# A three-stage transformer kernel: up weights rounded one block sooner, three WKV units moved ahead, ScalarE scales the quantised weights

## The chip, the cores and the metric

One core of a Trainium2 chip runs the whole program in one launch. The metric is device time in microseconds (us), the median of several runs. TensorE does the matmuls, VectorE (DVE), ScalarE (ACT) and GpSimd (POOL) the rest, SyncE (SP) issues most of the transfers. Each engine runs its own list of instructions in order, and semaphores tie the lists together.

## The reference

Two layers are computed on x (4 x 512 tokens of 512 channels):

```python
x = x + moe_ffn(bi_wkv(x, k, k, w0, u0, cond))      # layer 0
x = x + bitlinear_ffn(bi_wkv(x, k, k, w1, u1, cond))   # layer 1

def bi_wkv(r, k, v, w, u, time_emb):
    ek = exp(min(k, 30)); ekv = ek * v               # scanned along time, forward and backward, with a decay a channel
    euk = exp(min(u + k, 30))
    num = nf + nb - ekv + euk * v
    den = df + db - ek + euk
    return sigmoid(r) * (num / max(den, 1e-8)) * (0.8 + 0.2 * tf)

moe_ffn: 16 experts of inner width 352, each token goes to its best two, plus a shared SwiGLU of width 704
bitlinear_ffn: weights rounded to -1, 0, 1 by their mean, activations to 8 bits, silu, gelu, layer norm between
```

In both layers k and v of the WKV are the side input, and in layer 1 everything but sigmoid(r) can be had before layer 0 is finished: num / den depends on the side input alone. The kernel calls this quotient `ratio`, and works it out in 16 units (4 batches x 4 groups of 128 channels, 512 steps of time each).

## The kernel before

The program is three blocks one after the other, with a barrier of all engines between them.

**First stage** (0 to 365 us): the WKV of layer 0 on VectorE and GpSimd, the shared expert on TensorE for one batch behind, and the routing of tokens. Products in float32 precision are made of three matmuls on high and low parts (`fp32r`): ScalarE copies the high part, GpSimd or VectorE subtracts it to get the low part. In the stage's tail the last batch (b = 3) is left: VectorE does `choose()`, `hidden(3, 0)`, `place_rows()` (slots of tokens, lists of experts by block, the scale of the quantised weights) and then `hidden(3, 1)` to `hidden(3, 5)` (L745). ScalarE does `tanh` (L497), then `evict` of batch 2, then in turn `tanh(3, f)` and `h_hi(3, f)` (L596). GpSimd issues the 32 indirect DMAs that scatter tokens to `xslots` (L426), with `h_lo(3, f)` (L406) between them; 11 of them stand behind `h_lo(3, 5)`. TensorE's down products (L795) of batch 3 want all six low parts. `y_out` on SP stores the results.

**Expert stage** (365 to 781 us): 47 blocks of 128 rows, sorted by expert. Per block i TensorE turns the rows of block i+1 (L1195), multiplies by the up weights (`up`, L1213, 24 matmuls), turns the hidden rows of block i-1 (`turn_h`, L1203) and multiplies by the down weights for block i-2 (`down`, L1224). ScalarE's list in block i is: high part of the rows of block i+1 (`a_hi`, L1021), tanh (L1057), copy of the turned hidden rows (`b_hi`, L1027), eviction of block i-2 (`evict`, L1035), and `split_up`: where block i is the first of its expert (`more[i]`), it rounds the up weights of the *next* expert chunk by chunk (`wuh`, four chunks, L1040), and GpSimd subtracts (`wul`, L1003). `wuh`, `wul` and `wd` have two buffers by expert number, `rawu` (the raw weights) has one, so SP loads a chunk of it (L940) as soon as GpSimd has done the one before (`pool_lo`). SP's list in block i: rows of block i+3, store of block i-3, every third block a load of k and of a piece of quantised weights, `down_weights` of block i-2 (L947) and `up_weights` of block i+1, each under an If.

Beside this, every three blocks VectorE does one WKV unit of layer 1 and a piece (1 of 16) of the quantised weights. By `part` = i % 3: part 0 finishes the last unit's ratio (L1122), multiplies (L1132) and scans (L1118, four); part 1 joins the scans (L1136), scales the piece (L1140), multiplies and adds (L1158, L1161), takes a maximum (L1163); part 2 rounds the piece (L1143), clips k for the next unit (L1112, L1113) and takes a reciprocal (L1166). In each block it also does the low part of the next rows (`a_lo`, L1092) first, and the two hidden operations (L1097, L1102). ScalarE does the exponentials (L1013, L1015) and `ternary` (L1071) in part 2, and waits for the rounded piece ahead of tanh (L1053). Blocks 0 to 5 are written out, 6 to 41 are a loop of six blocks, 42 to 46 are written out.

**Third stage** (781 to 1076 us): sums, layer 1 from `ratio` and the quantised weights. The diff does not touch it.

## Time and profile before

| | us |
|---|---|
| median of 3 runs | 1079.27 (1076.93 to 1082.23) |
| the profiled execution | 1077.55 |
| its span from the first to the last instruction | 1075.8 |
| PE, DVE, ACT, POOL busy | 805.2, 866.0, 500.8, 391.7 |
| mean granted TensorE clock | 0.913 |

A row of the timeline gives start, duration, engine, line and operation, output and inputs, a count where like instructions were merged, and in brackets the time that the engine stood idle before it and what released it. Durations that the profile calls PE's are pipelined: the distance between starts is what counts.

### The profile page before, as it was taken

Reading aid. Unit: us, or ns where it says so; the run is one execution under the profiler, and the core shown is the slowest. Engines: PE = TensorE matmul, PEld = TensorE weight load, DVE = VectorE, ACT = ScalarE, POOL = GpSimd, SP = SyncE. Lnnn points to the kernel's source line nnn. Section 1 sums busy time; section 2 is a strip of 40 time slices with the busy share of each in tenths; the row PEclk is TensorE's granted clock in tenths of the full one; section 3 lists DMA queues with packets and bytes.
Section 4 is the critical chain, followed back from the end, with each engine's and each line's share of the span. In section 5 each row is a group of like instructions: output and inputs, shape, how many; then the busy total and the mean of one; then the engine's idle time right before and its main releaser. Section 6 shows DMA issues by size and latency. Waiting matters only on the chain. (4 is left out here: it accounts for less than half of the span.)

```text
span 1075.8 us, 14832 instructions
## 1 busy us (share of the span) xinstructions
PE 805.2 (75%) x3807; PEld 571.3 (53%) x3808; DVE 866.0 (80%) x932; ACT 500.8 (47%) x810; POOL 391.7 (36%) x304
## 2 busy tenths in 40 slices
PE   1027859798998689979979888999806667767774
PEld 1025647576776477757757666868503333333332
DVE  7998969999842089987979868989726999999885
ACT  3334633323212243443344342543316789888884
POOL 3863323444238460235053250430063454442111
PEclk9999869989899889989989998999956899999998
DMA  4328734320024765557545546473184443341111
GB/s 123 103 64 274 254 108 147 120 106 30 1 98 157 256 208 172 174 164 221 191 151 193 183 153 208 148 227 126 48 268 107 107 108 98 88 99 30 40 40 39
DMA packets 66241, 146.00 MB, mean 136 GB/s; under 512 B 7731, under 2 KB 7731, under 8 KB 65907
## 3 DMA queue, kind: packets, MB, share of 16 engines
q1 hardware_dynamic: 54422, 112.68, 31.9%
q0 software_dynamic: 9728, 25.17, 9.4%
q10 hardware_dynamic: 2016, 7.34, 2.0%
q8 instruction: 23, 0.38, 0.2%
q14 instruction: 52, 0.43, 0.1%
HBM read 103.75 MB, written 41.42 MB: 135 GB/s over the span
## 5 line engine op out<-in xcount | busy, mean ns | idle before, releaser
L1003 POOL TENSOR_TENSOR wul<-rawu,wuh 128x704 f32 (+1 forms) x64 | 116.7, 1853 | 239.7 <-ACT wuh L1040 239.7
L1213 PE MATMUL ps<-wuh,ah 128*128 x376 | 134.7, 358 | 29.4 <-POOL wul L1003 27.8
L1224 PE MATMUL ps_o<-wd,bh 128*128 (+1 forms) x282 | 132.3, 605 | 6.5 <-DMA wd<-w 3.9
L1213 PE MATMUL ps<-wuh,al 128*128 x376 | 127.6, 339 | 0.0
L1213 PE MATMUL ps<-wul,ah 128*128 x376 | 127.4, 339 | 0.0
L777 PE MATMUL ps_u<-xh,s13h 128*128 128x512 f32 (+1 forms) x192 | 84.2, 439 | 40.4 <-DVE hf L613 19.6
L1540 PE MATMUL ps_i<-wq,xqT 128*128 128x512 bf16 x256 | 71.1, 441 | 33.9 <-DVE pre L1487 32.8
L1213 PEld LDWEIGHTS ps<-wuh,ah 128*128 128x128 f32 x376 | 76.4, 203 | 37.3 <-issue 37.0
L777 PE MATMUL ps_u<-xl,s13h 128*128 128x512 f32 (+1 forms) x192 | 80.8, 421 | 0.0
L777 PE MATMUL ps_u<-xh,s13l 128*128 128x512 f32 (+1 forms) x192 | 80.2, 418 | 0.0
L1224 PEld LDWEIGHTS ps_o<-wd,bh 128*128 128x128 f32 (+1 forms) x282 | 50.6, 194 | 54.7 <-issue 54.7
L1057 ACT ACTIVATE gatev<-ps 128x352 f32<-128x352 f32 x47 | 21.7, 463 | 118.9 <-PE ps L1213 75.9
L1213 PEld LDWEIGHTS ps<-wul,ah 128*128 128x128 f32 x376 | 76.8, 204 | 0.2 <-issue 0.2
L1213 PEld LDWEIGHTS ps<-wuh,al 128*128 128x128 f32 x376 | 76.1, 202 | 0.0
L1583 PE MATMUL ps_z<-wq,hqT 128*128 128x512 bf16 x256 | 62.8, 402 | 13.6 <-ACT hqT L1377 13.6
L777 PEld LDWEIGHTS ps_u<-xh,s13h 128*128 128x128 f32 (+1 forms) x192 | 38.1, 199 | 55.7 <-DVE hf L613 36.9
L1035 ACT ACTIVATE y_sb<-ps_o 128x512 f32<-128x512 f32 x47 | 28.1, 598 | 84.9 <-PE ps_o L1224 84.2
L1540 PEld LDWEIGHTS ps_i<-wq,xqT 128*128 128x128 bf16 x256 | 27.1, 110 | 73.0 <-issue 53.0
L1092 DVE TENSOR_TENSOR al<-ps_x,ah 128x512 fp32r<-128x512 f32 x47 | 31.8, 677 | 38.5 <-ACT ah L1021 38.4
L406 POOL TENSOR_TENSOR hl<-hf,hh 128x512 fp32r<-128x512 f32 (+1 forms) x24 | 33.1, 1385 | 73.8 <-ACT hh L504 73.7
L757 PE MATMUL ps_t<-ident,mixed 128*128 128x128 f32 x64 | 11.9, 317 | 63.4 <-DVE mixed L217 63.4
L1351 POOL TENSOR_TENSOR rstd<-msv,half 128x1 f32<-128x1 f32 x16 | 13.9, 869 | 110.8 <-ACT msv L1402 110.8
(222 smaller groups left out, 2127.7 us busy)
## 6 DMA issues: line engine op xcount, KB each, us to landing
rawu<-w SPq DMA_DIRECT2D x64, 352.0 KB, 3.4
rows_in<-xslots SPq DMA_DIRECT2D x47, 256.0 KB, 3.5
yslots<-y_sb SPq DMA_DIRECT2D x47, 256.0 KB, 3.2
xslots<-zero SPq DMA_DIRECT2D x9, 1280.0 KB, 6.2
k_in<-kT SPq DMA_DIRECT2D x32, 256.0 KB, 3.9
wd<-w SPq DMA_DIRECT2D x32, 256.0 KB, 3.0
piece<-wp SPq DMA_DIRECT2D x16, 512.0 KB, 5.7
raw<-wp ACTq DMA_DIRECT2D x14, 512.0 KB, 3.8
```

Source lines behind the costliest of these rows:

```text
L406: pool.tensor_tensor(hl[0:r, f], hf[0:r, f % 2], f32(hh[0:r, f]), ALU.subtract).then_inc(s["h_lo"], 1)
L757: last = pe.transpose(ps_t[:, t], m[:, t * P:(t + 1) * P], ident[:])
L777: last = pe.matmul(ps_u[0:r, f % 2, w], l_, r_[:, b % 2, c], start=(c == 0 and i == 0), stop=(c == CK - 1 and i == 2))
L1003: pool.tensor_tensor(buffer(wul, n, j), rawu[:, j], f32(buffer(wuh, n, j)), ALU.subtract).then_inc(s["pool_lo"], 1)
L1035: act.activation(y_sb[:, p], ps_o[:], ACT.Copy).then_inc(s["y_evicted"], 1)
L1057: act.activation(gatev[:], ps_1[:, p, 0:F], ACT.Tanh, scale=0.5).then_inc(s["tanh"], 1)
L1092: dve.tensor_tensor(al[:, p], ps_x[:], f32(ah[:, p]), ALU.subtract).then_inc(s["a_lo"], 1)
L1213: last = pe.matmul(ps[:, p, 0:F], l_[:, p, c], r_, start=(c == 0 and k == 0), stop=(c == CK - 1 and k == 2))
L1224: last = pe.matmul(ps_o[:], bh[0:r, p, f], buffer(wd, n, f)[0:r], start=f == 0, stop=f == FT - 1)
L1351: pool.tensor_tensor(col(rstd, t), col(msv, t), half[:, 0:1], ALU.pow).then_inc(s["rstd"], 1)
L1540: pe.matmul(ps_i[:, n * C:(n + 1) * C], xqT[:, t % 2, c], w1q[:, 2 * c + n // 2, (n % 2) * C:(n % 2 + 1) * C], start=c == 0, stop=False)
L1583: last = pe.matmul(ps_z[:], hqT[:, k], w2q[:, k // 2, (k % 2) * C:(k % 2 + 1) * C], start=k == 0, stop=k == IK - 1)
```

## The change

Three things are changed. (1) `split_up` for the expert behind block i+1 is done in block i, ahead of the eviction, where block i+1 is the first of its expert (in block 0 both that of block 0 and that of block 1); SP loads the raw weights one block sooner and GpSimd's loop is shifted to match. (2) Units 0 to 2 of layer 1's WKV are computed in the tail of the first stage (`early_units`), in buffers of the first WKV; the expert stage does the other 13, so its last eight blocks have none, and the loop ends at block 35. (3) The piece of quantised weights is scaled and offset by ScalarE in part 0 (`scaled`), clipped by VectorE in part 1 in one operation in place of two, and ScalarE's wait for it is moved behind the eviction.

```diff
+        EARLY = 3
+        decay1 = decay[:, 1].rearrange("p b c -> p (b c)")
+        out1 = unit_out[:].rearrange("p b c -> p (b c)")
+        u1 = unit_u[:].rearrange("p b c -> p (b c)")
+        def early_units(s, bufs, ps_d):
+            k_in, ev, uv, fw, bw = bufs[0], bufs[2][:, 0], bufs[3][:, 0], bufs[4], bufs[5]
+            def load_k1(sp, u):
+                if u >= 2:
+                    sp.wait_ge(s["l1_uv"], u - 1)
+                sp.dma_start(k_in[:, u % 2], kT[u // CK, u % CK]).then_inc(s[f"l1_k{u % 2}"], 16)
+            def exps1(act, u):
+                act.wait_ge(s["l1_clipped"], 2 * u + 1)
+                act.activation(ev[:, 1], ev[:, 1], ACT.Exp).then_inc(s["l1_exped"], 1)
+                act.wait_ge(s["l1_clipped"], 2 * u + 2)
+                act.activation(uv[:, 1], uv[:, 1], ACT.Exp).then_inc(s["l1_exped"], 1)
+            def clip1(dve, u):
+                dve.wait_ge(s[f"l1_k{u % 2}"], 16 * (u // 2 + 1))
+                wait(dve, s["l1_step"], 8 * (u - 1) + 6)
+                dve.tensor_scalar(ev[:, 1], k_in[:, u % 2], 30.0, None, ALU.min).then_inc(s["l1_clipped"], 1)
+                dve.tensor_scalar(uv[:, 1], k_in[:, u % 2], u1[:, u:u + 1], 30.0, ALU.add, ALU.min).then_inc(s["l1_clipped"], 1)
+            def scans1(dve, u):
+                held = ps_d[:, u:u + 1].to_broadcast([P, T])
+                dve.wait_ge(s["l1_exped"], 2 * u + 1)
+                dve.tensor_tensor(ev[:, 0], ev[:, 1], k_in[:, u % 2], ALU.mult).then_inc(s["l1_ev"], 1)
+                dve.wait_ge(s["l1_ev"], u + 1)
+                wait(dve, s["l1_ratio"], u)
+                for j in range(2):
+                    dve.tensor_tensor_scan(fw[:, j], held, ev[:, j], 0.0, ALU.mult, ALU.add).then_inc(s["l1_step"], 1)
+                for j in range(2):
+                    dve.tensor_tensor_scan(bw[:, j, ::-1], held, ev[:, j, ::-1], 0.0, ALU.mult, ALU.add).then_inc(s["l1_step"], 1)
+            def sums1(dve, u):
+                dve.wait_ge(s["l1_exped"], 2 * u + 2)
+                dve.tensor_tensor(uv[:, 0], uv[:, 1], k_in[:, u % 2], ALU.mult).then_inc(s["l1_uv"], 1)
+                dve.wait_ge(s["l1_step"], 8 * u + 4)
+                dve.scalar_tensor_tensor(out=fw[:, :, 0:T - 1], in0=bw[:, :, 1:T], scalar=decay1[:, u:u + 1],
+                                         in1=fw[:, :, 0:T - 1], op0=ALU.mult, op1=ALU.add).then_inc(s["l1_step"], 1)
+                dve.wait_ge(s["l1_uv"], u + 1)
+                dve.wait_ge(s["l1_step"], 8 * u + 5)
+                dve.tensor_tensor(fw[:], fw[:], uv, ALU.add).then_inc(s["l1_step"], 1)
+            def ratio1(dve, u):
+                dve.wait_ge(s["l1_step"], 8 * u + 6)
+                dve.tensor_scalar(fw[:, 1], fw[:, 1], 1e-8, None, ALU.max).then_inc(s["l1_step"], 1)
+                dve.wait_ge(s["l1_step"], 8 * u + 7)
+                dve.reciprocal(fw[:, 1], fw[:, 1]).then_inc(s["l1_step"], 1)
+                dve.wait_ge(s["l1_step"], 8 * u + 8)
+                dve.scalar_tensor_tensor(out=ratio[:, u], in0=fw[:, 0], scalar=out1[:, u:u + 1], in1=fw[:, 1],
+                                         op0=ALU.mult, op1=ALU.mult).then_inc(s["l1_ratio"], 1)
+            return load_k1, exps1, clip1, scans1, sums1, ratio1
         tok = at("tok", [P, NT, C], F32, D)
         with ExitStack() as st:
             s = sm
             mixed = wkv_bufs[-1]
+            load_k1, exps1, clip1, scans1, sums1, ratio1 = early_units(s, wkv_bufs, ps_d)
...
-                for b in range(B - 2, B):
-                    for t in range(TT):
-                        y_out(b, t)
+                y_out(B - 2, 0)
+                y_out(B - 2, 1)
+                sp.wait_ge(s["held"], 2)
+                load_k1(sp, 0)
+                load_k1(sp, 1)
+                y_out(B - 2, 2)
+                y_out(B - 2, 3)
+                load_k1(sp, 2)
+                for t in range(TT):
+                    y_out(B - 1, t)
...
                 tanh(b, 0)
                 for t in range(TT):
                     evict(b - 1, t)
+                    if t == 2:
+                        exps1(act, 0)
                 h_hi(b, 0)
                 for f in range(1, SFT):
                     tanh(b, f)
                     h_hi(b, f)
+                    if f % 2 == 0:
+                        exps1(act, f // 2)
...
+                    dve.wait_ge(s["x_lo"], NUNIT)
+                    dve.tensor_copy(ps_d[:], decay1).then_inc(s["held"], 1)
+                    dve.wait_ge(s["held"], 2)
...
-                for f in range(1, SFT):
-                    hidden(b, f)
+                clip1(dve, 0)
+                scans1(dve, 0)
+                hidden(b, 1)
+                sums1(dve, 0)
+                hidden(b, 2)
+                ratio1(dve, 0)
+                clip1(dve, 1)
+                hidden(b, 3)
+                scans1(dve, 1)
+                hidden(b, 4)
+                sums1(dve, 1)
+                ratio1(dve, 1)
+                clip1(dve, 2)
+                hidden(b, 5)
+                scans1(dve, 2)
+                sums1(dve, 2)
+                ratio1(dve, 2)
...
+            NV = NUNIT - EARLY
+            LOOPS = PER * NV // (2 * PER)
+            def has_unit(v):
+                return type(v) is not int or v < NV
...
-                with eng.Fori(1, NBLK // R) as j:
+                with eng.Fori(1, LOOPS) as j:
...
-                    ahead = not (type(i) is int and i >= NBLK - 2)
+                    ahead = not (type(i) is int and i >= NBLK - 3)
                     if not (type(i) is int and i >= NBLK - NROWS):
                         rows_load(i + NROWS, part, False)
                     if not (type(i) is int and i < 3):
                         store(i - 3, 1 - p)
+                    if part == 0 and (type(u) is not int or u >= 1) and has_unit(u + 1):
+                        k_load(u + 1, (p + 1) % 2, False)
                     if part == 0 and (type(u) is not int or 1 <= u < NUNIT - 1):
-                        k_load(u + 1, (p + 1) % 2, False)
                         piece_load(u + 1, (p + 1) % 2, False)
                     if type(i) is not int or i >= 2:
                         when_more(sp, i - 2, turn_after, down_weights)
                     if ahead:
-                        when_more(sp, i + 1, turn, up_weights)
+                        when_more(sp, i + 2, turn, up_weights)
...
+                when_more(sp, 1, turn, up_weights)
...
-                with pool.Fori(0, NBLK - 1) as i:
-                    when_more(pool, i, turn_after, split)
+                when_more(pool, 0, turn_after, split)
+                with pool.Fori(0, NBLK - 2) as i:
+                    when_more(pool, i + 1, turn_after, split)
...
-                    if not is_last(i):
+                    ahead = not (type(i) is int and i >= NBLK - 2)
+                    if is_first(i):
                         held[at] = looked_up(i)
+                    if ahead:
+                        held[at + 1] = looked_up(i + 1)
                     if not is_last(i):
                         a_hi(i + 1, 1 - p, not is_first(i))
-                    if part == PER - 1:
-                        act.wait_ge(s["rounded"], u + 1)
                     act.wait_ge(s["up_done"], i + 2)
                     if not is_first(i):
                         act.wait_ge(s["hidden"], i)
                     act.activation(gatev[:], ps_1[:, p, 0:F], ACT.Tanh, scale=0.5).then_inc(s["tanh"], 1)
                     if not is_first(i):
                         b_hi(i - 1, 1 - p)
+                    for k in ((at, at + 1) if is_first(i) else (at + 1,)) if ahead else ():
+                        follows, n = held[k]
+                        with act.If(follows > 0):
+                            split_up(n)
                     if type(i) is not int or i >= 2:
                         evict(i - 2, p)
-                    if not is_last(i):
-                        follows, n = held[at]
-                        with act.If(follows > 0):
-                            split_up(n)
+                    if part == 0:
+                        scaled(u, p)
                     if part == PER - 1:
                         ternary(u, part_parity(p, part))
-                        exps(u + 1)
+                        if has_unit(u + 1):
+                            exps(u + 1)
+                def scaled(m, p):
+                    act.wait_ge(s[f"w_in{p}"], 8 * (m - p) + 16)
+                    act.activation(piece[p][:], piece[p][:], ACT.Copy, bias=ROUND, scale=winv1[:, ds(m)]).then_inc(s["scaled"], 1)
                 def ternary(m, p):
+                    act.wait_ge(s["rounded"], m + 1)
...
+                    if part == 0 and has_unit(u):
                         dve.wait_ge(s["exped"], 2 * u + 1)
                         dve.tensor_tensor(ev[:, 0], ev[:, 1], k_in[:, p], ALU.mult).then_inc(s["ev_ready"], 1)
+                    if part == 1 and has_unit(u):
+                        dve.wait_ge(s["step"], STEPS * u + 4)
+                        dve.scalar_tensor_tensor(out=fw[:, :, 0:T - 1], in0=bw[:, :, 1:T], scalar=decay1[:, ds(u + EARLY)],
+                                                 in1=fw[:, :, 0:T - 1], op0=ALU.mult, op1=ALU.add).then_inc(s["step"], 1)
                     if part == 1:
-                        dve.wait_ge(s["step"], STEPS * u + 4)
-                        dve.scalar_tensor_tensor(out=fw[:, :, 0:T - 1], in0=bw[:, :, 1:T], scalar=decay1[:, ds(u)],
-                                                 in1=fw[:, :, 0:T - 1], op0=ALU.mult, op1=ALU.add).then_inc(s["step"], 1)
-                        dve.wait_ge(s[f"w_in{p}"], 8 * (u - p) + 16)
-                        dve.tensor_scalar(piece[p][:], piece[p][:], winv1[:, ds(u)], -1.0, ALU.mult, ALU.max).then_inc(s["scaled"], 1)
-                    if part == 2:
                         dve.wait_ge(s["scaled"], u + 1)
-                        dve.tensor_scalar(piece[p][:], piece[p][:], 1.0, ROUND, ALU.min, ALU.add).then_inc(s["rounded"], 1)
-                        if type(u) is not int or u < NUNIT - 1:
-                            clip(u + 1, 1 - p)
+                        dve.tensor_scalar(piece[p][:], piece[p][:], ROUND - 1.0, ROUND + 1.0, ALU.max, ALU.min).then_inc(s["rounded"], 1)
+                    if part == 2 and has_unit(u + 1):
+                        clip(u + 1, 1 - p)
...
-                early(NUNIT - 1, (NUNIT - 1) % 2, PER - 1)
-                late(NUNIT - 1, (NUNIT - 1) % 2, PER - 1)
-                finish(NUNIT - 1)
...
```

## Rows read from the trace of the kernel before

**Rows 1.** Timeline of PE: first transposes of hidden rows, one row a block.

```profile
396.96 0.49 PE L1203 MATMUL ps_h<-ident,hid 128*128 128x128 f32 x3
...
464.55 0.49 PE L1203 MATMUL ps_h<-ident,hid 128*128 128x128 f32 x3
...
491.54 0.49 PE L1203 MATMUL ps_h<-ident,hid 128*128 128x128 f32 x3
...
535.52 0.49 PE L1203 MATMUL ps_h<-ident,hid 128*128 128x128 f32 x3
...
561.32 0.49 PE L1203 MATMUL ps_h<-ident,hid 128*128 128x128 f32 x3
...
598.04 0.49 PE L1203 MATMUL ps_h<-ident,hid 128*128 128x128 f32 x3
605.20 0.49 PE L1203 MATMUL ps_h<-ident,hid 128*128 128x128 f32 x3
...
633.20 0.49 PE L1203 MATMUL ps_h<-ident,hid 128*128 128x128 f32 x3
...
661.58 0.49 PE L1203 MATMUL ps_h<-ident,hid 128*128 128x128 f32 x3
...
697.44 0.49 PE L1203 MATMUL ps_h<-ident,hid 128*128 128x128 f32 x3
...
723.84 0.49 PE L1203 MATMUL ps_h<-ident,hid 128*128 128x128 f32 x3
...
766.38 0.49 PE L1203 MATMUL ps_h<-ident,hid 128*128 128x128 f32 x3
```

**Rows 2.** Timeline of PE: two kinds of gap in the expert stage.

```profile
471.05 0.66 PE L1213 MATMUL ps<-wuh,ah 128*128 x1 [2.99 <-POOL wul L1003]
...
651.65 5.49 PE L1224 MATMUL ps_o<-wd,bh 128*128 x6 [3.35 <-DMA wd<-w]
```

**Rows 3.** Windows: stretch, its length, PE, PEld, DVE, ACT, POOL busy, PEclk, DMA, GB/s.

```profile
470.90:478.30 7.40, 7.25 (x28) 7.05 (x29) 3.57 (x5) 3.05 (x7) 4.89 (x3) 0.60 0.66 183
```

**Rows 4.** Timeline of POOL and of DVE at 553 to 561 us.

```profile
553.48 6.63 POOL L1003 TENSOR_TENSOR wul<-rawu,wuh 128x704 f32 x4 [5.91 <-ACT wuh L1040]
...
558.38 2.29 DVE L1122 SCALAR_TENSOR_TENSOR ratio<-fw,unit_out 128x512 f32 x1
```

**Rows 5.** Windows, DVE back to back: scans, join, sums, clips, reciprocal, ratio.

```profile
410.47:414.94 4.47, 4.47 (x26) 3.79 (x25) 4.47 (x5) 0.84 (x2) 0.00 (x0) 1.00 0.78 221
415.53:416.72 1.19, 1.19 (x8) 0.60 (x6) 1.19 (x3) 0.24 (x1) 0.00 (x0) 1.00 0.32 121
418.36:420.69 2.33, 2.33 (x17) 2.31 (x16) 2.26 (x5) 0.02 (x1) 0.00 (x0) 1.00 0.26 62
421.88:422.61 0.73, 0.73 (x3) 0.36 (x2) 0.73 (x3) 0.61 (x2) 0.00 (x0) 1.00 0.07 22
423.60:426.88 3.28, 3.28 (x23) 3.28 (x22) 3.28 (x2) 3.07 (x5) 0.00 (x0) 1.00 0.39 112
427.49:428.15 0.66, 0.66 (x7) 0.64 (x6) 0.66 (x3) 0.11 (x1) 0.00 (x0) 1.00 0.78 310
```

**Rows 6.** Timeline of DVE and POOL in the tail; last, ACT's exponentials by line.

```profile
320.99 0.69 DVE L609 SCALAR_TENSOR_TENSOR th<-th,ps_u 128x512 f32<-128x512 f32 x1 [10.82 <-ACT th L497]
...
345.46 1.27 POOL L406 TENSOR_TENSOR hl<-hf,hh 64x512 fp32r<-64x512 f32 x1
...
L164 ACT ACTIVATE uv<-uv 128x512 f32<-128x512 f32 x16 | 10.0, 624 | 1.6 <-DVE uv L156 1.6
```

**Rows 7.** Timeline at the start of the expert stage: ACT, SP's queue, PE.

```profile
382.93 3.42 ACT L1040 ACTIVATE wuh<-rawu 128x704 f32 x4 [0.30 <-DMA rawu<-w]
...
385.83 5.28 SPq L940 DMA_DIRECT2D rawu<-w  x4
...
392.66 0.60 PE L1195 MATMUL ps_x<-ident,rows_in 128*128 128x128 f32 x4
```

**Rows 8.** Issues of transfers: count, size, median us from issue to landing.

```profile
rawu<-w SPq DMA_DIRECT2D x64, 352.0 KB, 3.4
```

More of the change, by code:

```diff
@@ L906, in every_block @@
                 held = {}
-                for i in range(R * (NBLK // R), NBLK):
+                for i in range(R * LOOPS, NBLK):
                     body(i, i % 2, i // PER, i % PER, held, i)
@@ L1083, in _ @@
                 evict(NBLK - 2, (NBLK - 2) % 2)
-                act.wait_ge(s["rounded"], NW)
                 ternary(NW - 1, (NW - 1) % 2)
@@ L1121, in finish @@
                     dve.wait_ge(s["step"], STEPS * u + 8)
[L1122 to L1123 removed]
+                    dve.scalar_tensor_tensor(out=ratio[:, ds(u + EARLY)].rearrange("p a t -> p (a t)"), in0=fw[:, 0],
+                                             scalar=out1[:, ds(u + EARLY)], in1=fw[:, 1],
                                              op0=ALU.mult, op1=ALU.mult).then_inc(s["ratio"], 1)
```

15 lines of the change are left out of this document (6 added, 9 removed).

## The prediction

> **What bounds the kernel now.** I read the table of engines first, then the chain of waits, and then went through the expert stage (365.7 to 781 us) block by block, since the diff is mostly about it. TensorE is what sets its pace. Each block ends with the transposes of the block before it (L1203), so the distance between two such rows is the time of a block: 7.16 us where nothing disturbs it (598.04 to 605.20, [rows 1]). From 396.96 to 766.38 there are 44 blocks; 44 x 7.16 = 315.0, and the stage took 369.4, so 54.4 us are lost. They lie in few places [rows 1]:
> - 464.55 to 491.54 is two blocks: 27.0 - 14.3 = 12.7 lost. 535.52 to 561.32: 25.8 - 14.3 = 11.5. 605.20 to 633.20: 28.0 - 14.3 = 13.7. Together 37.9, in six blocks. Each of the six opens with TensorE idle for 3.0 to 3.1 us on GpSimd's wul (the row at 471.05 is one of six alike, [rows 2]), and the matmuls behind the gap run with a granted clock of 0.60 over the stretch, so mostly at the lower of the two levels (1.2 and 2.4 GHz) [rows 3]. These are the places where experts own a single block: the rounding of an expert's up weights begins only behind the eviction in the first block of the expert before it, and here that is the block directly ahead of its use.
> - 633.20 to 661.58, three blocks: 28.4 - 21.5 = 6.9 lost. There matmuls of the down product waited 3.35 us for wd, which SP issued late, again followed by slow ones [rows 2].
> - 697.44 to 723.84, three blocks: 26.4 - 21.5 = 4.9 lost, where two rounds of weights follow each other closely.
> - 396.96 to 464.55, nine blocks: 67.6 - 64.4 = 3.1 lost, of which I put 2 on the two blocks beside the first rounds.
>
> **Part 1, rounding one block sooner.** ScalarE's split of the next expert now follows tanh and the copy of the hidden rows in the block *before* the expert's first, ahead of the eviction. For a single-block expert that is one whole block (7.2 us) more lead; the late wul chunk was 3 us late, so all six idle gaps close as such. What comes late next?
> (a) VectorE against GpSimd. While GpSimd subtracts (four chunks, 6.63 us, [rows 4]) a VectorE operation of the WKV that normally costs 0.66 [rows 5] took 2.29 [rows 4]: 1.5 us more. With experts changing every block GpSimd is busy for about 25 us without a pause at the new pace. A WKV unit (three blocks, 21.5 us of TensorE) costs VectorE, by stretches in which it ran back to back, 4.47 scans, 1.19, 2.33, 0.73 clips, 3.28 reciprocal, 0.66 ratio and about 0.66 for the product of the same size: 13.3 [rows 5]; to this come three times the low part and the two hidden operations (0.61 and 0.99, the gaps between the last two pairs of these stretches; 4.8) and one pass over the piece (0.6): 18.7. Eight held operations add 12, so 31 stand against 21.5. VectorE may lag by some 5 us before the low part of the rows is missed, which leaves 4 to 5 us a burst. Laying out the three bursts by hand from these durations, the low part or the hidden rows come late by 4.3, 5.1 and 3.8 us. Each burst has one or two gaps long enough to lower the clock; a gap of 3 us cost a block 5.9 or so, that is about 2.5 on top [rows 1, 2]. I take 6.3 + 7.6 + 6.3 = 20.2.
> The Trainium skill (SBUF — State Buffer, Who interferes with whom) says that a VectorE operation in a two-port mode, or one with two SBUF inputs against a GpSimd operation that reads SBUF, and the GpSimd operation exclude one another for the whole instruction. The 2.29 above agrees. By that rule it is the instruction's kind that decides, and the same would hold wherever GpSimd is busy beside the WKV, in the first stage's tail too; that is the third rival.
> (b) ScalarE waits inside the split for the raw weights, whose load is released chunk by chunk by GpSimd: 1.66 subtract + 3.4 landing [rows 8] + 0.86 of rounding (a quarter of the split at 382.93, [rows 7]) + 0.5 taken for SP = 6.4 a chunk, under 7.16 but not by much. Queued behind that wait are the eviction, the scaling and the next block's high part. I price it at nothing in the forecast.
> (c) The wd stall. It needs two down products exactly one block apart while SP turns its loop; SP's loop is not shortened, but the third burst's delay falls between these two and covers it. So I count its 6.9 as gone, inside the 20.2.
> Bursts with their tail: 37.9 + 6.9 = 44.8 become 20.2, **24.6 saved**. If VectorE did keep up, the 6.9 would return instead.
> The pair at 697.44: the load of raw weights no longer queues behind a wd wait; 4.9 becomes 1.5, **3.4 saved**.
>
> **The price in block 0.** Expert 0 owns one block, so ScalarE has two splits to do in body 0, and the second waits for raw weights that GpSimd's first split releases. The first split ends at 386.35 (382.93 + 3.42), the four loads are issued from 385.83 to 391.1 [rows 7] and land 3.4 later [rows 8], so the second ends at 395.4. Scaling of piece 0 (about 1.2, twice the exponential of half the width, [rows 6]) stands behind it, then the high part and the low part of block 2, 1.2: 397.8. TensorE asked for the latter at 392.66 [rows 7]: 5.2 late, 2.6 of slow clock behind it, less the 2.1 of early losses that this idle time absorbs: **5.7 lost**. Bounds: 3 if the clock stays up, 9 if the loads land 1 later.
>
> **Part 2, three WKV units in the first stage's tail.** VectorE is nearly idle there (10.82 us ahead of the hidden operations at 320.99, [rows 6]), which is what makes it look free, and the three units leave the expert stage entirely. But the order is written out. ScalarE's exponentials of unit 1 stand ahead of tanh 3, and those of unit 2 ahead of tanh 5, and each waits for clips that VectorE does only after the reciprocal of the unit before. From 321.0: hidden 1.35, sums 3.1, hidden 1.35, ratio 4.35, clips 0.73, exponential and tanh 1.5, hidden 1.35, product and scans 5.1, hidden 1.35, sums 3.1, ratio 4.35, clips 0.73, exponential and tanh 1.5, hidden 1.35, high part 0.6, low part on GpSimd 1.27 = 33.1 [rows 5, 6]. The last low part is ready at 354.1 instead of 346.73 [rows 6]: 7.4. Some 15 semaphore steps and one or two operations held by GpSimd's low parts add 1.6. The down products of the last batch, all evictions and the last 11 scatters stand behind that low part, so the stage ends **9 later**. Bounds 7 and 13 (four held operations). Unit 0 fits into the idle time; the k loads are passed on SP behind the second y store, whose data is ready long before; unit 2's chain ends some 14 after hidden 5 and the down products need about 17, so it ends nothing.
> What it gives: VectorE's last eight blocks are free. They ran at TensorE's pace already (723.84 to 766.38 is six blocks in 42.5, [rows 1]), so by itself nothing.
>
> **Part 3, ScalarE scales.** A held piece operation leaves VectorE, the wait for the rounded piece moves behind the eviction. It lowers VectorE's demand by 0.7 to 2.2 a unit, which is in the 18.7 above. No term of its own (0 to -2). The loop over blocks is six blocks shorter and the unrolled end as much longer on every engine; I take 0, between -1 and 3 (the wait of 3.35 at 651.65 lay at such an edge of SP).
>
> **Sum.** 9.0 + 5.7 - 24.6 - 3.4 = -13.3 against the profiled execution's 1077.55: 1064.3. The median shown is 1079.27 and the profiled time lies 1.7 under it; I give **1065**.
>
> **Rivals.**
> 1. VectorE keeps up (GpSimd's idle slices are larger than I think). Bursts cost 1 each and the wd stall of 6.9 is back: 9.9 instead of 20.2: -34.9 - 3.4 + 14.7 = -23.6, 1054. For it: nothing in the bursts shows the low part late before. Against: a block took some 13 us there, and is to take 7.2.
> 2. The split is sooner but starved: chain (b) is longer than a block because loads land later than 3.4 when wd, rows and y share the engines. Each of the six keeps 2 idle and 2.5 of slow clock, 27 with 6 for wd: so 44.8 become 33: -11.8 - 3.4 + 14.7 = -0.5, 1077. For it: 6.4 and 7.16 are close. Against: loads of the next expert start early, with GpSimd's first chunk.
> 3. On the other side: VectorE in the tail is held throughout. Its two units ahead of hidden 5 hold 18 operations that have two SBUF inputs or can run in a two-port mode; if GpSimd's scatters hold them as its subtractions do (1.5 each), the tail costs 9 + 27 = 36 and the kernel takes 1091. It decides from a tail of 22, that is about 9 of the 18 held. For it: GpSimd issues 32 scatters there, nearly back to back. Against: a scatter only writes descriptors, and the routing operations of VectorE beside the first six are not stretched as far as I read. The Trainium skill (SBUF — State Buffer, SBUF: two separate sides) tells the mirror case, GpSimd kept from writing descriptors while VectorE runs a two-port operation; no run here shows it.
> 4. The loads are queued so that the split does not come sooner at all: the stalls stay, 9 + 5.7 - 3.4: 1089.
>
> **Chances.** Forecast (1058 to 1072) 0.47; rival 1 0.20; rival 2 (1072 to 1079) 0.19; rival 3 0.08; rival 4 0.06. Within 0.5% of 1079.27, that is 1073.9 to 1084.7, is about what a measurement can tell from no change. Faster: 0.47 + 0.20 + a third of rival 2 = 0.73; same: two thirds of it, 0.13; slower: 0.14. The range 1050 to 1079 leaves rivals 3 and 4 out and little on the low side.
>
> **What would show it.** In the profile after: the last low part of the first stage near 355 and the stage's end near 375 (else part 2 is wrong); a gap of about 5 ahead of block 2's transposes; no TensorE idle time of 3 us on wul at blocks 12, 13, 20, 21, 28, 29, but waits for the low part of the rows of 1 to 3 us in these bursts, VectorE operations of 2 us beside GpSimd; the transposes at 7.16 elsewhere. Wrong would be: waits of TensorE for the eviction, ScalarE idle on rawu inside the split, or scans and sums of 2 us and more in the tail.

## The result, and the profile after

| | median us | runs | ratio to before, 95% interval |
|---|---|---|---|
| before | 1078.34 | 1076.93 to 1082.23 | |
| changed | 1062.91 | 1060.89 to 1066.74 | 0.9892 (0.9852 to 0.9932) |

Faster by 1.1%, 2 us under the forecast of 1065. The profiled execution of the changed kernel took 1066.74 (span 1064.9), its slowest, against 1077.55. Timeline of PE, transposes of hidden rows (now L1303): these are blocks 0, 1, 10, 12, 18, 21, 26, 31, 36, 39 and 45. [rows 1] has those of the kernel before from block 1 on; its block 0 is the first row of the second fence below:

```profile
405.75 0.49 PE L1303 MATMUL ps_h<-ident,hid 128*128 128x128 f32 x3
...
419.39 0.49 PE L1303 MATMUL ps_h<-ident,hid 128*128 128x128 f32 x3
...
483.84 0.49 PE L1303 MATMUL ps_h<-ident,hid 128*128 128x128 f32 x3
...
502.75 0.49 PE L1303 MATMUL ps_h<-ident,hid 128*128 128x128 f32 x3
...
546.93 0.49 PE L1303 MATMUL ps_h<-ident,hid 128*128 128x128 f32 x3
...
571.05 0.49 PE L1303 MATMUL ps_h<-ident,hid 128*128 128x128 f32 x3
...
607.14 0.49 PE L1303 MATMUL ps_h<-ident,hid 128*128 128x128 f32 x3
...
648.82 0.49 PE L1303 MATMUL ps_h<-ident,hid 128*128 128x128 f32 x3
...
686.54 0.49 PE L1303 MATMUL ps_h<-ident,hid 128*128 128x128 f32 x3
...
710.60 0.49 PE L1303 MATMUL ps_h<-ident,hid 128*128 128x128 f32 x3
...
753.35 0.49 PE L1303 MATMUL ps_h<-ident,hid 128*128 128x128 f32 x3
```

Blocks 10 to 12 take 18.9 us (27.0 before), 18 to 21 take 24.1 (33.0), 26 to 31 take 41.7 (56.4), 36 to 39 take 24.1 (26.4). Not all is gain: blocks 31 to 36 take 37.7 (35.9), and blocks 0 to 1 take 13.6 where 392.34 to 396.96 was 4.6. Where the first stage ends is read from the load of the first rows; the copy of the weights' scale is an early mark of the same stage. PE, DVE and SP's queue before, then DVE and SP's queue after:

```profile
392.34 0.49 PE L1203 MATMUL ps_h<-ident,hid 128*128 128x128 f32 x3
...
310.00 0.17 DVE L700 COPY winv<-wmean 128x16 f32<-128x16 f32 x1
...
365.69 1.28 SPq L952 DMA_DIRECT2D rows_in<-xslots  x3
```

```profile
313.00 0.17 DVE L772 COPY winv<-wmean 128x16 f32<-128x16 f32 x1
...
378.15 1.28 SPq L1044 DMA_DIRECT2D rows_in<-xslots  x3
```

From mark to mark it is 65.15 against 55.69: the tail costs 9.46. The 3.0 ahead of the first mark lie where the change touches nothing; over all the runs below, this mark stands anywhere from 306.3 to 313.0.

Waits of the changed kernel (us in total, times, longest), over the whole execution:

```profile
ACT wuh L1135 <- DMA rawu<-w: 34.4, 28, 3.2
PE ps_x L1295 <- DVE al L1195: 12.5, 4, 5.9
PE ps_o L1324 <- ACT y_sb L1130: 9.1, 9, 1.8
PE ps L1313 <- POOL wul L1097: 5.1, 3, 3.2
PE ps_o L1324 <- DMA wd<-w: 3.2, 2, 2.7
```

and of the kernel before:

```profile
ACT wuh L1040 <- DMA rawu<-w: 4.8, 4, 1.8
PE ps L1213 <- POOL wul L1003: 27.8, 18, 3.1
```

The waits for wul went from 27.8 to 5.1 us. In their place ScalarE waits in its split for raw weights, 34.4, and TensorE for an eviction queued behind that split. Inside the first burst (ACT, SP's queue, PE):

```profile
488.39 0.79 ACT L1135 ACTIVATE wuh<-rawu 128x704 f32 x1 [0.83 <-DMA rawu<-w]
490.45 0.80 ACT L1135 ACTIVATE wuh<-rawu 128x704 f32 x1 [1.27 <-DMA rawu<-w]
493.26 0.79 ACT L1135 ACTIVATE wuh<-rawu 128x704 f32 x1 [2.01 <-DMA rawu<-w]
493.96 0.58 ACT L1130 ACTIVATE y_sb<-ps_o 128x512 f32<-128x512 f32 x1
```

```profile
472.86 1.49 SPq L1039 DMA_DIRECT2D wd<-w  x3
476.63 2.10 SPq L1032 DMA_DIRECT2D rawu<-w  x4
```

```profile
485.70 0.69 PE L1324 MATMUL ps_o<-wd,bh 128*128 x1 [1.37 <-ACT y_sb L1130]
...
494.94 2.84 PE L1324 MATMUL ps_o<-wd,bh 128*128 x6 [1.77 <-ACT y_sb L1130]
```

The last chunk is rounded at 494.05, the eviction starts at once, and TensorE stood 1.77 us before the down product that needs the evicted buffer. The raw loads of a burst's opening are issued behind the down weights' (472.86), though their buffer had been free since the expert before.

### The profile page after: what moved, and what is told of

It reads as the page before. It is cut to its first block and busy times, and to the rows that moved or that the text cites. A ratio compares the mean times of both kernels' runs of the same rounds, so it can differ in the third digit from the quotient of the medians.

```text
span 1064.9 us, 14693 instructions
## 1 busy us (share of the span) xinstructions
PE 793.9 (75%) x3807; PEld 562.7 (53%) x3808; DVE 845.6 (79%) x917; ACT 517.7 (49%) x826; POOL 394.1 (37%) x304
## 5 line engine op out<-in xcount | busy, mean ns | idle before, releaser
L1097 POOL TENSOR_TENSOR wul<-rawu,wuh 128x704 f32 (+1 forms) x64 | 114.1, 1814 | 210.3 <-ACT wuh L1135 210.2
L1313 PE MATMUL ps<-wuh,ah 128*128 x376 | 128.8, 343 | 6.7 <-POOL wul L1097 5.1
L1313 PE MATMUL ps<-wul,ah 128*128 x376 | 123.3, 328 | 0.0
L1313 PE MATMUL ps<-wuh,al 128*128 x376 | 123.2, 328 | 0.0
L1640 PE MATMUL ps_i<-wq,xqT 128*128 128x512 bf16 x256 | 67.6, 424 | 30.5 <-DVE pre L1587 29.4
L1683 PE MATMUL ps_z<-wq,hqT 128*128 128x512 bf16 x256 | 68.5, 429 | 13.7 <-ACT hqT L1477 13.7
L1313 PEld LDWEIGHTS ps<-wuh,ah 128*128 128x128 f32 x376 | 72.8, 194 | 9.6 <-issue 9.3
L1313 PEld LDWEIGHTS ps<-wul,ah 128*128 128x128 f32 x376 | 73.3, 195 | 0.2 <-issue 0.2
L1313 PEld LDWEIGHTS ps<-wuh,al 128*128 128x128 f32 x376 | 72.7, 193 | 0.0
L867 PEld LDWEIGHTS ps_u<-xh,s13h 128*128 128x128 f32 (+1 forms) x192 | 38.4, 200 | 56.4 <-DVE hf L685 37.5
L1135 ACT ACTIVATE wuh<-rawu 128x704 f32 (+1 forms) x64 | 48.8, 792 | 35.1 <-DMA rawu<-w 34.4
```

The source lines that it names most:

```text
L867: last = pe.matmul(ps_u[0:r, f % 2, w], l_, r_[:, b % 2, c], start=(c == 0 and i == 0), stop=(c == CK - 1 and i == 2))
L1097: pool.tensor_tensor(buffer(wul, n, j), rawu[:, j], f32(buffer(wuh, n, j)), ALU.subtract).then_inc(s["pool_lo"], 1)
L1135: act.activation(buffer(wuh, n, j), rawu[:, j], ACT.Copy).then_inc(s["wu_hi"], 1)
L1313: last = pe.matmul(ps[:, p, 0:F], l_[:, p, c], r_, start=(c == 0 and k == 0), stop=(c == CK - 1 and k == 2))
L1640: pe.matmul(ps_i[:, n * C:(n + 1) * C], xqT[:, t % 2, c], w1q[:, 2 * c + n // 2, (n % 2) * C:(n % 2 + 1) * C], start=c == 0, stop=False)
L1683: last = pe.matmul(ps_z[:], hqT[:, k], w2q[:, k // 2, (k % 2) * C:(k % 2 + 1) * C], start=k == 0, stop=k == IK - 1)
```

## The experiments

Each is the changed kernel with the edit shown, unless it says otherwise. Times are medians beside the kernel before on the same chip; the ratio is the safer number, since before itself moved between 1074.4 and 1078.3. The last columns are of the profiled execution alone: the tail from the copy of the scale to the load of the first rows, and the transposes of hidden rows from block 0 to block 46, both read as above.

| run | median | ratio, 95% interval | tail | blocks 0 to 46 |
|---|---|---|---|---|
| before | | | 55.7 | 380.8 |
| changed | 1062.91 | 0.9892 (0.9852 to 0.9932) | 65.2 | 354.4 |
| e1 eviction first | 1068.06 | 0.9930 (0.9892 to 0.9968) | 65.0 | 365.2 |
| e2 without part 1 | 1079.53 | 1.0035 (1.0001 to 1.0068) | 65.0 | 372.1 |
| e3 without part 3 | 1062.65 | 0.9866 (0.9798 to 0.9935) | 65.0 | 357.0 |
| e4 without part 2 | 1051.76 | 0.9763 (0.9695 to 0.9831) | 55.9 | 354.1 |
| e5 tail in another order | 1054.54 | 0.9783 (0.9742 to 0.9823) | 58.7 | 354.9 |
| e6 second split in block 1 | 1059.30 | 0.9854 (0.9816 to 0.9892) | 65.0 | 347.6 |
| e7 up loads first | 1063.97 | 0.9881 (0.9838 to 0.9923) | 65.0 | 358.2 |
| e8 before and part 3 | 1070.63 | 0.9942 (0.9917 to 0.9966) | 55.7 | 374.8 |
| e9 before, one wait moved | 1074.62 | 0.9988 (0.9962 to 1.0013) | 55.7 | 380.9 |
| e10 two raw buffers, up loads first | 1058.74 | 0.9850 (0.9800 to 0.9900) | 65.0 | 354.4 |
| e11 parts 1 and 3, second split in block 1 | 1049.70 | 0.9752 (0.9704 to 0.9800) | 55.9 | 351.8 |
| e12 parts 1 and 3, two raw buffers | 1048.43 | 0.9750 (0.9699 to 0.9801) | 55.8 | 352.5 |

The tail comes out alike to 0.2 us in every run that has the same order in it, so this column tells parts apart that the medians blur. The blocks column is coarser. Behind block 1 the changed kernel, e4, e5 and e6 do the same work apart from where three units are done, and took 340.7, 342.7, 343.6 and 340.0 us, so 3 us in it say little. The changes in time also differ by how they are taken: against the changed kernel e4 and e5 gain 11 and 8 us by their medians, 14 and 12 by their ratios.

**e1: does the eviction suffer from its place?** `evict(i - 2, p)` stands ahead of the `for k in ...: split_up(n)`.

> The changed kernel with ScalarE's eviction of the block before last moved ahead of the split (the split still a block sooner than in the kernel before). Theory S (what the change left over in the bursts is ScalarE sitting inside the split, waiting for raw weights, with the eviction queued behind it): TensorE's waits for the eviction, 9.1 us over 9 in the profile after, fall to about nothing, and with the slow clock that follows each the bursts get back 8 to 12 us: about 1053. The split itself ends 2 to 3 us later in each changing block, which has a whole block of slack. Theory V (VectorE held beside GpSimd makes low part and hidden rows late, as the prediction had it): order on ScalarE is of no matter, 1061 to 1064. Theory C (the chain of raw weights, landing, rounding, subtraction, next load, is longer than a block, so a burst drifts whatever ScalarE does): the waits for the eviction go and waits for the low part of the up weights take their place, 1060 to 1066.

Slower than the changed kernel by 4 to 5 us, though the intervals overlap; its blocks 0 to 46 took 10.9 more. All three theories missed. Its waits:

```profile
ACT wuh L1135 <- DMA rawu<-w: 30.1, 28, 2.8
PE ps_x L1295 <- DVE al L1195: 23.2, 10, 6.0
PE ps_o L1324 <- ACT y_sb L1130: 2.5, 2, 1.4
```

The eviction's share goes (9.1 to 2.5) and the low part's grows (12.5 to 23.2), since the high part of the next rows now stands behind a split that ends later. In that run's burst:

```profile
562.16 0.80 ACT L1135 ACTIVATE wuh<-rawu 128x704 f32 x1 [2.30 <-DMA rawu<-w]
...
564.85 0.58 ACT L1116 ACTIVATE ah<-ps_x 128x512 fp32r<-128x512 f32 x1
```

Behind the split's end (562.96) come the conversion and two exponentials, and only then the high part. So moving the eviction away only changed which operation stands behind the waiting ScalarE and is late. That the time comes back when ScalarE waits less is not shown by this run; e7 and e10 test it.

**e2, e3, e4: one part undone each.** e2: the loads and the split of part 1 back where they were. e3: `scaled` off ScalarE, VectorE scales and clips in two operations; ScalarE's wait for the rounding stays in `ternary`. e4: `EARLY = 0`, no units in the tail.

> The changed kernel with its first part alone undone: loads, rounding and subtraction of the up weights stand where they were in the kernel before; the three early units and ScalarE's scaling stay. If all of the gain in the expert stage is the split's (bursts 32.1, the pair in blocks 36 to 39 2.3, less 9.0 in blocks 0 to 1, plus 3.1 in blocks 1 to 10: net 28.5 by the marks of the two profiles), 1063 + 28 = 1091, 1088 to 1094, slower than the kernel before by the cost of the tail. If the early units or ScalarE's scaling have a share in the gain of the bursts, it is less: 1080 to 1087.

> The changed kernel with its third part alone undone: VectorE scales and clips the quantised weights in two steps as in the kernel before, ScalarE doesn't scale. Prediction's term was a gain of 0 to 2 us for that part, so 1063 to 1065. By theory S ScalarE is the engine that ran short in the bursts and the part put another operation on it, so undoing it costs nothing or gives 0 to 2 back: 1061 to 1063. By theory V it costs, as VectorE gets the longer of two operations back: 1065 to 1067.

> The changed kernel with its second part alone undone: all sixteen units of the second WKV run in the expert stage, as in the kernel before, none in the first stage's tail. Tail: the stage ends 9.4 us sooner. Expert stage: blocks 39 to 45 took 42.75 us after and 42.54 before, so the units that come back there cost nothing. 1063 - 9.4 = 1053.5, 1051 to 1056. If the early units bought something in the expert stage that the marks don't show (end code of the last unit, code of the unrolled blocks), 1056 to 1063.

e4 is the clearest: 11 us back, the tail 9.3 shorter and the blocks no longer (354.1 against 354.4). Beside part 1 the early units bought nothing in the expert stage and cost the whole tail.

e3's median is that of the changed kernel, but its interval, 0.9798 to 0.9935, would hide 5 us either way, and its blocks behind block 1 took 345.6 against 340.0 to 343.6 in the four runs above. In blocks 18 to 21, the second burst, VectorE was busy 26.63 of 26.89 us. A clip took 1.92 beside GpSimd's subtraction, where the two clips together take 0.73 alone ([rows 5]), and TensorE waited for the hidden rows, and for low parts (1.3 in two waits):

```profile
542.51:569.40 26.89, 23.04 (x113) 16.96 (x111) 26.63 (x22) 14.11 (x23) 17.88 (x9) 1.00 0.72 231
```

```profile
555.80 1.92 DVE L1209 TENSOR_SCALAR ev<-k_in 128x512 f32<-128x512 f32 x1
...
560.61 0.55 PE L1301 MATMUL ps_h<-ident,hid 128*128 128x128 f32 x3 [1.03 <-DVE hid L1199]
```

In the changed kernel the same blocks have VectorE busy 23.18 of 24.12 us and no wait for it. So without part 3 VectorE does fall behind in that burst; what it costs over the whole is not measured.

e2 lost 17 us, not 28: the two parts left in it had a gain that my sum of marks had put down to the split. Its blocks took 8.7 less than before's; 3.5 of that lie in blocks 36 to 39 and 3.3 in blocks 26 to 31. e8 below has part 3 alone and the same 3.7 in blocks 26 to 31, but took 26.0 in blocks 36 to 39 where e2 took 22.9. So without part 1 the early units may have bought 3 us there; this is one execution of each.

**e5: is the tail's cost its order?** The units are the same.

```diff
                 scans1(dve, 0)
                 hidden(b, 1)
                 sums1(dve, 0)
+                clip1(dve, 1)
                 hidden(b, 2)
                 ratio1(dve, 0)
-                clip1(dve, 1)
                 hidden(b, 3)
                 scans1(dve, 1)
                 hidden(b, 4)
+                hidden(b, 5)
                 sums1(dve, 1)
-                ratio1(dve, 1)
                 clip1(dve, 2)
-                hidden(b, 5)
+                ratio1(dve, 1)
```

ScalarE's `exps1(act, 1)` stays behind `h_hi(b, 2)`, `exps1(act, 2)` goes behind `h_hi(b, 5)`.

> The changed kernel with the same three early units in another order among VectorE's hidden rows: hidden rows 1, 3, 4 and 5 no longer stand behind a reciprocal or a clip that waits, ScalarE's exponentials of units 1 and 2 stand where their clips are already done (behind hidden rows 2 and 5). Theory O (the tail's 9.4 us are the price of the order: the last hidden row came 11 us late because sums, ratio and clip of unit 1, 8.2 us, and scans of unit 1, 5.2 us, stood ahead of it): the last hidden row comes about 1 us later than in the kernel before, the stage gives 7 to 9 us back, 1054 to 1056. Theory W (three units are more work than the tail has idle VectorE, whatever the order: 41 us of units and 7 of hidden rows from 316.6 on, against a stage that would end near 369): it gives 2 to 4 back, 1059 to 1061.

8 us back by the medians, as theory O had it, and 6.5 in the tail. ScalarE and TensorE in the tail of the changed kernel, then e5's mark, last low part and load of the first rows:

```profile
353.34 0.63 ACT L316 ACTIVATE ev<-ev 128x512 f32<-128x512 f32 x1 [8.35 <-DVE ev L323]
...
358.45 0.79 PE L885 MATMUL ps_y<-s2h,hh 64*128 64x512 f32 x1 [10.18 <-POOL hl L474]
```

```profile
309.32 0.17 DVE L773 COPY winv<-wmean 128x16 f32<-128x16 f32 x1
...
347.18 1.58 POOL L474 TENSOR_TENSOR hl<-hf,hh 64x512 fp32r<-64x512 f32 x1
...
368.00 1.28 SPq L1045 DMA_DIRECT2D rows_in<-xslots  x3
```

The last low part starts 37.9 us behind the mark instead of 44.1 (357.14 - 313.00; it was 35.5 before). 65.15 - 58.68 = 6.5 of the 9.5 were order; the other 3.0 remain.

**e6: the double split of block 0.** `(at,)` in block 0, `(at, at + 1)` in block 1.

> The changed kernel with the second of the two splits of block 0 put into block 1 (block 0: one split; block 1: two; then one a block, a block sooner than before, as in the changed kernel). Theory B (block 0 to 1 took 13.6 us against 4.6 because ScalarE waits in the second split for raw weights whose loads wait for GpSimd's subtractions of the first, with the low part's high half queued behind it): blocks 0 to 1 come back to 5 to 7 us, block 1 to 2 stays near 7.2 as one split ahead of it is already there, total 1055 to 1058. Rival: the first changing blocks stand so close that the double split costs the same wherever it is, and blocks 1 to 2 take what blocks 0 to 1 lose: 1061 to 1064.

Blocks 0 to 1 fell from 13.6 to 7.6 us and 1 to 2 stayed at 7.2, so theory B for the place. The size is less sure: e3, e4 and e5, which leave the two splits in block 0, took 11.3 to 11.4 there, and by the medians e6 gains 3.6, under the 5 to 8 expected, with overlapping intervals. TensorE now waited 2.2 us for rows there (`rows_in`), which SyncE loads behind its raw loads.

**e7, e10, e12: why ScalarE waits for raw weights.** e7 exchanges two statements of SyncE:

```diff
+                    if ahead:
+                        when_more(sp, i + 2, turn, up_weights)
                     if type(i) is not int or i >= 2:
                         when_more(sp, i - 2, turn_after, down_weights)
-                    if ahead:
-                        when_more(sp, i + 2, turn, up_weights)
```

> The changed kernel with SyncE's loads of the raw up weights ahead of its loads of the down weights in each block. At the opening of the first burst the down weights were issued at 472.86 to 474.35, the raw up weights at 476.63, and ScalarE waited in its split at 479 to 483. Theory Q (ScalarE's 31.5 us of waits for raw weights come from SyncE's order: the loads stand behind the down weights' wait for TensorE, while the buffer has long been free): openings of bursts lose those waits, ScalarE's sum falls to 15 to 20 us and TensorE's waits for the eviction to under 5, 1056 to 1060. Theory C (they come from the round of one chunk, landing 4.0, rounding 0.8, subtraction 1.8 and its place in GpSimd's queue, issue): inside a burst nothing changes, and the down weights, now behind GpSimd's subtractions in SyncE's queue, come late: their waits rise from 3.2 us to 6 to 12, 1063 to 1070.

e10 adds a second buffer for the raw weights to that, so that a load waits for a rounding and for the subtraction one expert further back:

```diff
+                            sp.wait_ge(s["wu_hi"], freed[j])
+                            sp.wait_ge(s["pool_lo"], freed[j])
-                            sp.wait_ge(*lo_count(n, j))
```

(`freed[j]` is `NU * n + j + 1`; `pool_lo` starts at `NU`. The raw weights and `wd` also change places in SBUF, so that both buffers fit.)

> The changed kernel with two buffers for the raw up weights, and their loads ahead of the down weights' in SyncE's queue: a load waits for ScalarE's rounding of the weights before and for GpSimd's subtraction of those before them, so the chain no longer goes through the last subtraction, and the down weights no longer stand behind it. Theory S (what is left of the losses in bursts and of the 9.0 us in block 0 to 1 is ScalarE sitting in the split for raw weights, whatever is queued behind it, eviction or the next high half): ScalarE's waits for raw weights fall from 31.5 to under 10 us, TensorE's for the eviction from 9.1 to under 2, blocks 0 to 1 take 8 to 10 us, total 1047 to 1053. Theory G (GpSimd is the bound in a burst, four subtractions of 1.8 us to a block of 7.16): ScalarE's waits fall, TensorE waits for the low part of the up weights in their place, 1055 to 1061. Theory N (no link): 1061 to 1064.

e12 has the two buffers, the down weights first, and no early units.

> Without the early units, and with two buffers for the raw up weights, but the down weights' loads ahead of the up weights' in SyncE's queue, as in the changed kernel (the run with two buffers had them behind, and there TensorE's waits for the down weights rose from 3.2 to 6.3 us and blocks 12 to 18 took 50.2 us against 44.2). Theory D (those down weights were what took the place of ScalarE's waits): blocks 12 to 18 come back to 44 to 45, ScalarE's waits for raw weights stay under 25 us, blocks 0 to 1 near 7: 1058.7 less 11.1 for the tail less 3 to 6 = 1042 to 1045. Theory O (the order behind the down weights keeps ScalarE waiting as before, two buffers or one): waits for raw weights near 30 us, 1047 to 1051.

e7 and e10 are to be read beside the changed kernel, e12 beside e4, which also has no early units:

| | waits for raw weights | for the eviction | for wd | blocks 0-1 | blocks 10-12 | blocks 12-18 |
|---|---|---|---|---|---|---|
| changed | 34.4 | 9.1 | 3.2 | 13.6 | 18.9 | 44.2 |
| e7 | 28.0 | 5.2 | 6.7 | 13.7 | 15.6 | 50.0 |
| e10 | 21.4 | 4.7 | 6.3 | 6.9 | 14.9 | 50.2 |
| e4 | 38.4 | 10.5 | 4.0 | 11.4 | 17.5 | 45.6 |
| e12 | 34.1 | 11.2 | 3.0 | 7.8 | 18.3 | 45.3 |

At the opening of the first burst blocks 10 to 12 lose 4.6 (18.9 less two of 7.16) in the changed kernel, 1.2 in e7 and 0.6 in e10, with no wait for the eviction left there: theory S holds in this place, and it is the order of the loads that does it, since e12, two buffers with the down weights first, took 18.3. In block 0 it is the second buffer: 6.9 in e10 and 7.8 in e12, but 13.7 in e7. ScalarE's waits as a whole fell to 21.4, not under 10 as theory S asked; the order alone brings 6 of the 13 us (e7), the second buffer alone 4 (e12 beside e4), which leaves them near the 30 of theory O.

Over the stage this brought nothing: blocks 0 to 46 of e10 took the same 354.4 as without it, and e7 came out as theory C had it. In e10 blocks 12 to 18 gave 6.0 back, more than the runs with the down weights first differ by there (43.9 to 45.6 with part 1 in). Blocks 18 to 21 gave back 1.8, 26 to 31 2.2 and 36 to 39 1.3, which is no more than such runs differ by. Its median is in theory G's range, but not by theory G's mechanism: the waits for wul stayed at 5.1. In blocks 12 to 18 the down weights take the place. e10, SP's queue and PE:

```profile
495.41 1.88 SPq L1044 DMA_DIRECT2D wd<-w  x3
...
505.13 1.49 SPq L1044 DMA_DIRECT2D wd<-w  x3
```

```profile
498.32 1.12 PE L1330 MATMUL ps_o<-wd,bh 128*128 x2 [1.55 <-DMA wd<-w]
501.29 3.57 PE L1330 MATMUL ps_o<-wd,bh 128*128 x4 [1.85 <-DMA wd<-w]
```

Their two buffers come free only when a down product ends, one block ahead of the next use. With the down weights first (e12) blocks 12 to 18 are back at 45.3, as in e4; theory D had this right, but not the total. A third buffer for them was not tried.

**e8, e9: part 3 alone, and its moved wait alone.** Both from the kernel before. e9 only takes `act.wait_ge(s["rounded"], u + 1)` from ahead of the tanh and puts it into `ternary`.

> The kernel before with the third part alone: ScalarE scales the quantised weights, VectorE clips in one operation, and ScalarE's wait for the rounded piece stands at the conversion and no longer ahead of the tanh. With the split undone the changed kernel came out 12 us sooner than the sum of marks asked (1079.5 against 1091), and its blocks 0 to 46 took 372.1 us against 380.8 before. If the third part makes that difference: 1070 to 1073. If the early units make it (three units fewer in the expert stage): 1076 to 1079.

> The kernel before with one line moved: ScalarE's wait for VectorE's rounding of the piece stands at the conversion that needs it, and no longer ahead of the tanh of the same block; VectorE still scales and rounds in two operations. The profile before has ScalarE's tanh waiting for that rounding 29.9 us over 9 times, up to 5.0 each, where the third part alone (1070.6 us) has none. Theory M (the third part's 5.8 us are this moved wait: a late tanh makes hidden rows and their transposes late): 1070 to 1072. Theory L (they are the shorter VectorE work, two operations of 1.15 us and less against one): 1075 to 1078.

Part 3 alone is worth 5.8 us, outside the prediction's 0 to 2; e2 differs from it by 9 us, the price of the tail once more. The moved wait isn't the reason. It was the third largest of ScalarE's waits before (385 to 765 us),

```profile
ACT gatev L1057 <- DVE piece L1143: 29.9, 9, 5.0
```

and taking it away left blocks 0 to 46 at 380.9: ScalarE's waits for TensorE's product rose from 72.7 to 102.9 us in its place. So it is the operation: VectorE's two passes over the pieces took 30.9 us before, the one left in e8 18.4. The gain lies in two places. Blocks 1 to 10 took 67.6 before and 66.2 in e8; VectorE was busy 66.55 of the 67.59 us there, so it was full. Blocks 26 to 31, before and then e8:

```profile
605.20:661.58 56.38, 45.48 (x187) 33.21 (x185) 40.12 (x44) 19.91 (x35) 21.94 (x12) 0.85 0.49 158
```

```profile
603.98:656.71 52.73, 41.99 (x188) 32.07 (x186) 37.92 (x42) 21.96 (x37) 21.22 (x12) 0.90 0.52 169
```

That is 3.7 us at a clock of 0.90 instead of 0.85. e2, which has the part too, took 53.1 and 66.2 in these two places, and e9 56.0 and 67.6, as before. GpSimd's subtractions were shorter as well, 1831 ns each against 1864, but TensorE's waits for wul were not (28.6 us in e8, 27.8 before). What raised the clock in blocks 26 to 31 is not settled.

**e11: parts 1 and 3 without the two prices.**

> The changed kernel without the early units and with the second split of block 0 put into block 1, so the first and the third part alone, without the two prices. If costs add: 1051.8 (early units undone) less what blocks 0 to 1 gave back in the run with the later split (13.64 to 7.59 us by the marks, 6.1; 3.6 by the medians) = 1046 to 1048. If the tail and block 0 share a cost (with the early units in the tail VectorE and the queues are busier at the start of the expert stage), 1049 to 1052.

2 us under e4, within the intervals. Blocks 0 to 1 fell only from 11.4 to 10.7, with a wait for rows that e4 has not:

```profile
PE ps_x L1272 <- DMA rows_in<-xslots: 3.8, 1, 3.8
```

```profile
375.17 15.27 SPq L1006 DMA_DIRECT2D rawu<-w  x8
390.49 3.06 SPq L1018 DMA_DIRECT2D rows_in<-xslots  x3
```

SyncE sits in the eight raw loads issued ahead of its loop, most of them waiting for GpSimd, and the rows of block 3 are loaded only behind them. e11 and e12 are the fastest, 2.5% under the kernel before; they and e4 cannot be told apart.

## Why the prediction came out where it did

The time was right to 2 us, by terms that in part made up for each other. Of its three signs of being wrong two came, waits of TensorE for the eviction (9.1 us) and ScalarE idle on the raw weights inside the split (34.4); the third, slow scans and sums in the tail, only in one addition of 2.1.
- **Tail, +9.0:** measured 9.46 from mark to mark, 11 by the medians of undoing it. Right in mechanism too: the exponentials waited for clips (8.35 at 353.34). The last low part was ready at 358.4 (357.14 + 1.25), 355.4 less the 3.0 ahead of the mark, against 354.1 reckoned and 1.6 for steps. Rival 3 is out: in the tail the scans took 2.34 a pair and the additions 1.2 to 2.1. What the prediction did not draw from its own finding that the units bring nothing at the end: that part 2 as a whole is a loss.
- **Bursts with wd, 44.8 to 20.2:** measured 4.6 + 2.6 + 5.9 = 13.1. That is 7 better, and step (a), VectorE held beside GpSimd until the low part is late, is the one that failed. TensorE's waits from 470 to 660 us, the three bursts, name no VectorE:

```profile
PE ps_o L1324 <- ACT y_sb L1130: 6.6, 7, 1.8
PE ps_o L1324 <- DMA wd<-w: 3.2, 2, 2.7
```

VectorE's lag never reached TensorE; rival 1 was right about VectorE, by a narrow margin (23.18 of 24.12 us in the second burst), and e3 shows step (a)'s mechanism at work once VectorE has a pass more to do. The slow clock counted behind each gap did not come either: it was granted in full over the three bursts, where the same blocks had 0.81, 0.90 and 0.85 before (windows, columns as in [rows 3]):

```profile
483.84:502.75 18.91, 15.38 (x77) 11.36 (x74) 13.90 (x14) 14.31 (x24) 15.34 (x10) 1.00 0.66 208
546.93:571.05 24.12, 22.74 (x112) 17.00 (x111) 23.18 (x21) 14.82 (x24) 17.06 (x9) 1.00 0.77 250
607.14:648.82 41.68, 36.84 (x188) 28.52 (x185) 38.42 (x43) 20.13 (x34) 16.70 (x9) 1.00 0.65 212
```

- **(b), priced at nothing:** this is what TensorE waited for, 9.1 us of evictions behind the split. e1 shows that another operation is late once the eviction is out of the way, and e7 and e10 that the eviction's waits shrink with ScalarE's. The prediction had named the queue, and worked the chunk's round out at 6.4, under a block. It took 3.4 for the landing, where the loads of the changed kernel took 4.0 (median), and it left out that the loads start late, behind the down weights in SyncE's queue. This is rival 2's mechanism, a split that is sooner but starved, at less than rival 2's price: 13.1 us lost, not 33.
- **(c), the wd stall gone:** it stayed, 2.7 at 641.83 of [rows 2]'s 3.35. There the burst's delay did not cover it.
- **Block 0, 7.8 less 2.1:** measured 9.0 less 3.1. TensorE waited 5.89 for the low part of block 2 (5.2 reckoned). It is not ScalarE alone: e6 and e11 show SyncE in the same loads.
- **Pair at 697.44, -3.4:** measured -2.3. Ahead of it blocks 31 to 36, for which there was no term, took 1.9 more.
- **Part 3, nothing:** beside part 1 too small for e3's interval to show, 5.8 alone (e8).
- The sum, by marks (the expert stage from the first rows' load to TensorE's first transposes of the next stage, 378.15 to 768.16 and 365.69 to 781.08): 3.0 ahead of the tail + 9.5 - 25.4 in the expert stage + 2.0 behind it = -11 between the two profiled executions; by the medians -15.4. The two stretches that the change is about gave 15.9 where the prediction had 13.3; the 5.0 outside them lie where the runs differ without a change. What made up for the 7 us of the bursts was 1.1 at the pair, 1.9 in blocks 31 to 36, 1.0 between the first rows' load and block 0, and smaller pieces. None of them was foreseen, so it is in part luck that the forecast came out within 2 us.

The Trainium skill (SBUF — State Buffer, Who interferes with whom) has a VectorE operation with two SBUF inputs and a GpSimd operation that reads SBUF exclude one another. The trace agrees (2.29 us before, [rows 4], against 0.66 alone, [rows 5]). How much of it anyone waits for is another matter: in the bursts of the changed kernel TensorE did not, in e3's second burst it did.

## What to carry to other kernels

An in-order engine that waits for a transfer inside a step makes late whatever stands behind it; moving one operation out of the way makes the next one late (e1), so price the wait itself, and look first for where the transfer is queued. When a lead is won on one set of buffers, the set with the same rhythm and no lead is the next bound (wd in e7 and e10). Work put into an engine's idle time costs by its order among the operations that others wait for, 6.5 of 9.5 us here, and if it frees an engine that sets no pace it isn't worth even the rest (e4). Look at how full that engine is first: in the same burst nobody waited for VectorE when it was busy 23.2 of 24.1 us, and TensorE did when it was 26.6 of 26.9 (e3).

## What the runs showed of the hardware that was not expected

SyncE's queue needs time to turn from one conditional load to the next: at 474.35 the down weights' issue ended, at 476.63 the raw weights' began, 2.3 us later with the buffer free. One of VectorE's operations of 1 us in three blocks, moved to ScalarE, made the kernel before faster by 5.8 us, though TensorE's own waits for VectorE hardly changed (6.0 us before, 5.9 in e8); 3.7 us of it lie in five blocks whose granted clock was 0.90 instead of 0.85.
